# A graph attention loop that weights its gathered features head by head, and an additive loop with longer lags

**Profile.** The page is one execution under the profiler, slowest core; times in us unless marked ns, Lnnn a source line. Parts: engine busy times, 40 slices in busy tenths (PEclk is TensorE's granted clock), DMA queues, the critical chain, the costliest instruction groups (busy, mean ns, idle before and its releaser), DMA issues. The chain is left out here.

```text
span 5709.2 us, 84770 instructions
## 1 busy us (share of the span) xinstructions
PE 3998.9 (70%) x18200; PEld 2343.1 (41%) x18200; DVE 2869.3 (50%) x7918; ACT 1429.6 (25%) x3396; POOL 2960.0 (52%) x2967
## 2 busy tenths in 40 slices
PE   3488593988888822999999999425666666666525
PEld 2232241545555502444444444114555555555401
DVE  7798524333333354555555555554444444444447
ACT  0222202333333302333333333011111111111125
POOL 0000002777777630655555555305888888888810
PEclk9999796788888756999999999565555555555557
DMA  1122242222222202333333333026666666666540
GB/s 31 34 66 65 74 140 51 69 69 69 69 69 68 57 1 62 108 98 96 98 97 98 97 97 91 1 70 129 96 96 95 98 96 95 97 96 95 89 99 12
DMA packets 515407, 447.75 MB, mean 78 GB/s; under 512 B 175623, under 2 KB 430678, under 8 KB 515030
## 3 DMA queue, kind: packets, MB, share of 16 engines
q0 software_dynamic: 180992, 211.97, 20.6%
q1 hardware_dynamic: 334294, 234.52, 15.1%
HBM read 336.65 MB, written 109.55 MB: 78 GB/s over the span
## 5 line engine op out<-in xcount | busy, mean ns | idle before, releaser
L744 POOL DMA_INDIRECT gathered<-table,idx x1088 | 1038.1, 954 | 1633.7 <-DMA idx<-in_src_rows 1128.7
L1282 POOL DMA_INDIRECT sums<-gathered,idx x808 | 1301.6, 1611 | 417.9 <-issue 227.4
L1388 PE MATMUL bank<-zact,att_cells 128*64 128x512 f32 (+1 forms) x1212 | 686.1, 678 | 0.7 <-ACT zact L1449 0.5
L744 POOL DMA_INDIRECT wide<-table,idx x528 | 503.6, 954 | 248.4 <-issue 135.1
L1208 PE MATMUL bank<-msg,gathered 128*128 128x128 f32 x1616 | 418.8, 441 | 262.1 <-DVE msg L1250 262.1
L1494 DVE TENSOR_REDUCE neg_raw<-bank 80x1 f32<-80x512 f32 (+1 forms) x404 | 276.6, 685 | 613.6 <-PE bank L1388 613.6
L1455 ACT ACTIVATE msg<-bank,neg_top 80x512 f32<-80x512 f32 (+1 forms) x404 | 275.7, 682 | 1127.0 <-DVE neg_top L1496 1122.5
L1208 PEld LDWEIGHTS bank<-msg,gathered 128*128 128x128 f32 x1616 | 359.7, 328 | 315.0 <-DVE msg L1250 161.7
L1268 DVE TENSOR_TENSOR idx<-picked,partial 128x4 int32<-128x4 f32 x202 | 33.3, 165 | 802.8 <-DMA sums<-gathered,idx 802.1
L1190 PE MATMUL bank<-w_L_gnn_k2f_W,edge_rows 64*128 64x128 f32 x1616 | 418.8, 438 | 9.9 <-DMA edge_rows<-in_attr_rows 9.9
L1224 ACT COPY gathered<-bank 128x512 f32<-128x512 f32 x202 | 118.2, 585 | 1108.4 <-DMA sums<-gathered,idx 1102.5
(11 more groups left out here) (312 smaller groups left out, 6371.8 us busy)
## 6 DMA issues: line engine op xcount, KB each, us to landing
zact<-in_src_flat SPq DMA_DIRECT2D x202, 256.0 KB, 3.5
dst_row<-local_rows SPq DMA_DIRECT2D x606, 64.0 KB, 2.8
edge_rows<-in_attr_rows SPq DMA_DIRECT2D x202, 128.0 KB
gathered<-table,idx POOLq DMA_INDIRECT x1088, 2.8
sums<-gathered,idx POOLq DMA_INDIRECT x808, 3.6
sums<-wide SPq DMA_DIRECT2D x8, 1600.0 KB
counts<-wide SPq DMA_DIRECT2D x4, 3000.0 KB, 13.0
counts<-fm_ab SPq DMA_DIRECT2D x4, 3000.0 KB, 12.3
```

What stands on the lines that cost most here:

```text
L744: pool.indirect_dma_start(out=g[:, j, :], out_offset=None, in_=table, in_offset=bass.IndirectOffsetOnAxis(ap=k.idx[t.slot][:, j:j + 1], ax ...
L1282: pool.indirect_dma_start(out=k.sums[t.two][j], out_offset=bass.IndirectOffsetOnAxis(ap=k.idx[t.slot][:, j:j + 1], axis=0), in_=out_rows(t ...
L1388: mm = pe.matmul(score_bank(t), a.att[h][:, :], k.zact[t.two][:, h, :], start=False, stop=(h == a.zs - 1))
```

**Old kernel.**

- time, median of 3 runs (lowest to highest): 5712.13 us (5711.93 to 5720.22)
- profiled execution, its time and its span: 5710.95 us, 5709.2 us
- TensorE matmul busy: 3998.9 us (70%)
- GpSimd busy: 2960.0 us (52%)
- VectorE busy: 2869.3 us (50%)
- ScalarE busy: 1429.6 us (25%)
- additive loop, first gather issued: at 961 us
- GAT loop, first gather issued: at 2280 us

**Computes.**

```python
# additive layer: 4 heads of 32
projected = (x @ W).reshape(N, HEADS, OUT_CH)
src, dst = projected[row], projected[col]
scores = jnp.einsum('ehc,hc->eh', jnp.tanh(src + dst), att)
scores = jnp.exp(scores - jnp.max(scores, axis=0, keepdims=True))
out = jax.ops.segment_sum(src * scores[:, :, None], col, num_segments=N)
normalizer = jax.ops.segment_sum(scores, col, num_segments=N)
out = out / jnp.maximum(normalizer, 1e-12)[:, :, None]
...
# GAT layer: 2 heads of 128
xl = (h @ Wl + bl).reshape(n, H, D)
xr = (h @ Wr + br).reshape(n, H, D)
e = jax.nn.leaky_relu(xl[src] + xr[dst], NEG_SLOPE)
alpha = _segment_softmax(jnp.einsum('ehd,hd->eh', e, att), dst, n)
out = jax.ops.segment_sum(xl[src] * alpha[..., None], dst, num_segments=n).mean(axis=1)
```

**Modification.** GAT's `sums` now has the gathered columns of one head and one part as the stationary matrix (128 x 128) and that head's 32 weight columns as the moving one, eight products a tile where there were four of 256 moving columns. The result has features on the partitions, so `copy_sums`, `turn_sums`, their buffers and their semaphores go, and ScalarE copies the sums into `partial`, which VectorE did before. GAT's order on TensorE becomes scores, features, sums, turn_top, turn. In the additive loop the scores stand two turns behind their features instead of one, the turn four instead of three and the sums five instead of four.

```diff
@@ -243,7 +243,6 @@
     k.zact = [k.sb(f"zact{i}", [P, 2, TILE]) for i in range(2)]
 
     k.raised = [k.msg[i][:, :, :].rearrange("p j f -> p (j f)") for i in range(2)]
-    k.tile_rows = [k.sb(f"tile_rows{i}", [k.soft2.cells, HEADS2 * F]) for i in range(2)]
     k.top_cells = [k.sb(f"top_cells{i}", [k.soft2.cells, WIN]) for i in range(2)]
     k.counts = [a[:, :, :].rearrange("p a n -> p (a n)").bitcast(FP16)[:, 0:GROUP * k.cells].rearrange(
         "p (t c) -> p t c", c=k.cells) for a in (k.wide, k.fab)]
@@ -1311,13 +1310,10 @@
         return k.bank[5 if gat else 4 + t.two][:, 0:SUB * cells]
 
     def sum_bank(t):
-        return k.bank[6][0:cells, 0:width] if gat else k.bank[6 + t.two][:, 0:cells]
-
-    def turned_bank(t):
-        return k.bank[7][:, 0:heads * cells]
+        return k.bank[6 if gat else 6 + t.two][:, 0:cells]
 
     def top_bank(t):
-        return k.bank[7][0:heads, 256:256 + WIN]
+        return k.bank[7][0:heads, 0:WIN]
 
     def weights(t):
         return k.edge_rows[t.two][:, 0:SUB * cells].rearrange("p (j c) -> p j c", c=cells)
@@ -1327,7 +1323,7 @@
 
     with Stage(k, name) as st:
         idx_loaded, gathers_begun, rows_loaded = gather_sems(st, DEEP)
-        loads_begun, scores_begun, turns_begun = st.sem("loads_begun"), st.sem("scores_begun"), st.sem("turns_begun")
+        loads_begun, scores_begun, turns_begun, sums_begun = st.sem("loads_begun"), st.sem("scores_begun"), st.sem("turns_begun"), st.sem("sums_begun")
         dst_loaded = [st.sem(f"dst_loaded{i}") for i in range(DEEP)]
         win_loaded = [st.sem(f"win_loaded{i}") for i in range(DEEP)]
         onehot_t_ready, z_ready, slope_ready, act_ready = (st.sem("onehot_t_ready"), st.sem("z_ready"),
@@ -1335,7 +1331,6 @@
         score_ready, top_found, top_ready = st.sem("score_ready"), st.sem("top_found"), st.sem("top_ready")
         raised_ready, turned, weight_ready = st.sem("raised_ready"), st.sem("turned"), st.sem("weight_ready")
         sums_ready, kept = st.sem("sums_ready"), st.sem("kept")
-        copied, sums_turned = st.sem("copied"), st.sem("sums_turned")
         cells_ready, top_turned, top_kept, best = (st.sem("cells_ready"), st.sem("top_turned"),
                                                    st.sem("top_kept"), st.sem("best"))
         with st.block() as block:
@@ -1402,39 +1397,27 @@
                     pe.wait_ge(cells_ready, t.t + 1)
                     wait_count(pe, best, t.t)
                     wait_count(pe, top_kept, t.t)
-                    wait_count(pe, kept, t.t - 1)
                     pe.sem_inc(turns_begun, 1)
                     pe.matmul(top_bank(t), a.own[:, :], k.top_cells[t.two][:, :], start=True,
                               stop=True).then_inc(top_turned, 1)
 
                 def sums(t):
+
                     pe.wait_ge(weight_ready, t.t + 1)
-                    wait_count(pe, copied if gat else kept, t.t if gat else t.t - 1)
+                    wait_count(pe, kept, t.t if gat else t.t - 1)
+                    pe.sem_inc(sums_begun, 1)
                     g = gathered(k, t.slot, width)
-                    if gat:
-                        for j in range(SUB):
-                            mm = pe.matmul(sum_bank(t), weights(t)[:, j, :], g[:, j, :], start=(j == 0),
-                                           stop=(j == SUB - 1))
-                    else:
-                        for j in range(SUB):
-                            mm = pe.matmul(sum_bank(t), g[:, j, :], weights(t)[:, j, :], start=(j == 0),
-                                           stop=(j == SUB - 1))
+                    for j in range(SUB):
+                        for z in range(a.zs):
+                            own = cells // a.zs
+                            mm = pe.matmul(sum_bank(t)[:, z * own:(z + 1) * own], g[:, j, z * F:(z + 1) * F],
+                                           weights(t)[:, j, z * own:(z + 1) * own], start=(j == 0 and z == 0),
+                                           stop=(j == SUB - 1), skip_group_check=True)
                     mm.then_inc(sums_ready, 1)
-
-                def turn_sums(t):
-                    pe.wait_ge(copied, t.t + 1)
-                    wait_count(pe, kept, t.t)
-                    pe.wait_ge(best, min(t.t + 2, k.tiles) if isinstance(t.t, int) else t.t + 2)
-                    pe.sem_inc(turns_begun, 1)
-                    for h in range(heads):
-                        mm = pe.transpose(turned_bank(t)[:, h * cells:(h + 1) * cells],
-                                          k.tile_rows[t.two][:, h * F:(h + 1) * F], k.ident[0:cells, 0:cells])
-                    mm.then_inc(sums_turned, 1)
                 if gat:
-                    over_tiles(pe, k.tiles, [(3, scores), (5, turn_sums), (1, features), (4, sums), (3, turn),
-                                             (3, turn_top)], head=2, ring=DEEP)
+                    over_tiles(pe, k.tiles, [(3, scores), (1, features), (4, sums), (3, turn_top), (3, turn)], head=2, ring=DEEP)
                 else:
-                    over_tiles(pe, k.tiles, [(2, scores), (1, features), (3, turn), (4, sums)], head=2,
+                    over_tiles(pe, k.tiles, [(3, scores), (1, features), (4, turn), (5, sums)], head=2,
                                ring=DEEP)
 
             @block.scalar
@@ -1455,23 +1438,22 @@
                     act.activation(raised(t), score_bank(t), ACT.Exp, bias=k.neg_top[0:cells, bass.ds(t.t, 1)],
                                    accum_out=k.weight_sum[0:cells, bass.ds(t.t, 1)]).then_inc(raised_ready, 1)
 
-                def copy_sums(t):
-                    act.wait_ge(sums_ready, t.t + 1)
-                    wait_count(act, sums_turned, t.t - 1)
-                    act.copy(k.tile_rows[t.two][:, :], sum_bank(t)).then_inc(copied, 1)
-
                 def keep_sums(t):
                     act.wait_ge(sums_ready, t.t + 1)
-                    c = F // heads
-                    for h in range(heads):
-                        m = act.copy(a.partial[h * c:(h + 1) * c, 0, bass.ds(t.t, 1), :].rearrange(
-                            "p t n -> p (t n)"),
-                            sum_bank(t)[h * c:(h + 1) * c, h * stride:h * stride + WIN])
+                    if gat:
+                        m = act.copy(a.partial[:, :, bass.ds(t.t, 1), :].rearrange("p z t n -> p z (t n)"),
+                                     sum_bank(t).rearrange("p (z c) -> p z c", z=heads)[:, :, 0:WIN])
+                    else:
+                        c = F // heads
+                        for h in range(heads):
+                            m = act.copy(a.partial[h * c:(h + 1) * c, 0, bass.ds(t.t, 1), :].rearrange(
+                                "p t n -> p (t n)"),
+                                sum_bank(t)[h * c:(h + 1) * c, h * stride:h * stride + WIN])
                     m.then_inc(kept, 1)
                 if gat:
-                    over_tiles(act, k.tiles, [(3, raise_scores), (1, activate), (4, copy_sums)], head=2, ring=DEEP)
+                    over_tiles(act, k.tiles, [(3, raise_scores), (1, activate), (4, keep_sums)], head=2, ring=DEEP)
                 else:
-                    over_tiles(act, k.tiles, [(2, raise_scores), (1, activate), (4, keep_sums)], head=2, ring=DEEP)
+                    over_tiles(act, k.tiles, [(3, raise_scores), (1, activate), (5, keep_sums)], head=2, ring=DEEP)
 
             @block.vector
             def _(dve):
@@ -1510,22 +1492,16 @@
                 def best_of_nodes(t):
                     at = window_base(k, dve, t)
                     dve.wait_ge(top_turned, t.t + 1)
-                    wait_count(dve, sums_turned, t.t - 1)
                     dve.tensor_copy(k.rows[0:heads, bass.ds(t.t * WIN, WIN)], top_bank(t)).then_inc(top_kept, 1)
                     wait_count(dve, best, t.t)
                     m = k.node_top[:, bass.ds(at, WIN)]
                     dve.tensor_tensor(m, m, top_bank(t), ALU.max).then_inc(best, 1)
 
-                def keep_sums(t):
-                    dve.wait_ge(sums_turned, t.t + 1)
-                    dve.tensor_copy(a.partial[:, :, bass.ds(t.t, 1), :].rearrange("p z t n -> p z (t n)"),
-                                    k.bank[7][:, 0:heads * (cells + stride)].rearrange(
-                                        "p (z c) -> p z c", z=heads)[:, :, 0:WIN]).then_inc(kept, 1)
                 if gat:
-                    over_tiles(dve, k.tiles, [(3, tops), (5, keep_sums), (0, onehots), (1, leaky),
-                                              (3, edge_weights), (3, best_of_nodes)], head=2, ring=DEEP)
+                    over_tiles(dve, k.tiles, [(3, tops), (0, onehots), (1, leaky), (3, best_of_nodes),
+                                              (3, edge_weights)], head=2, ring=DEEP)
                 else:
-                    over_tiles(dve, k.tiles, [(0, onehots), (2, tops), (3, edge_weights)], head=2, ring=DEEP)
```

(1 more changed line is left out.)

**Outcome.** New time over old: 1.0207, so slower.

The kernel got slower: 5831.09 us (8 runs, 5819.37 to 5847.04) against 5712.53 us for the kernel before (8 runs), a ratio of 1.0207 with a 95% interval of 1.0193 to 1.0221. The profiled execution after has a span of 5830.2 us, 121.0 more than before.

| stretch | before, us | after, us | difference |
|---|---|---|---|
| ahead of the additive loop | 961.4 | 961.5 | +0.1 |
| additive loop | 1032.4 | 1070.8 | +38.4 |
| between the loops | 286.4 | 283.3 | -3.1 |
| GAT loop | 1308.7 | 1392.1 | +83.4 |
| behind the GAT loop | 2120.3 | 2122.6 | +2.2 |

The account below looks back on a forecast made before the run. The prediction took TensorE to bound the GAT loop and GpSimd's issues the additive loop. From 5712 us it took 26 gained in GAT and added 10 for stalls and drain: 5696, stated as 5695 us, range 5580 to 5725.

Parts of the forecast that it names:

- The GAT turn gets 0.26 - 0.08 = 0.18 us shorter, of which 0.13 was counted: GAT loop: dropping the turn of the sums saves 0.26 us, sixteen records cost 0.08 more; 0.13 kept for modelled ends.
- The loading of 128 columns limits the product, not its moving columns: GAT sums: a 128-column load comes about every 0.12 us, also with 32 moving columns; sixteen records take 2.02 us.
- 202 x 0.13 = 26 us gained: GAT loop: 0.13 us saved in each of 202 turns, 26 us in all.
- filled with matmuls: GAT loop: TensorE sets the pace, its 6.40 us turn being full of matmuls.
- The rival in which a record's time follows its moving columns (5571 us): GAT sums: load and columns one after the other, sixteen records about 1.45 us; kernel near 5571 us; no own chance.
- Longer lags can't shorten the additive loop, and freed buffers come a turn later: Additive loop: GpSimd's issues set 5.02 us a turn; later sums free gather buffers later; 10 us for stalls and drain.
- The strongest way to slower (about 5735 us): Loads of 0.13 us eat GAT's gain; late buffers cost the additive loop 0.15 us a turn, 30 us; slower 0.20.

**Why the prediction was wrong.**

The forecast was 5695 us, a little faster, with a chance of 0.20 for slower, and the kernel took 5831.09. The main cause of the slowdown is the clock that TensorE is granted in the GAT loop. It fell from 1.00 to 0.90 of full speed and made that loop 83.4 us longer, of 121.0 in all. What brings it down is the form of the sums, sixteen records with 32 moving columns each. With the GAT part of the change alone the kernel took 5795.49 us; with 64 columns and all else equal, the clock was 1.00 and it took 5670.91 us. What inside the chip ties the clock to this form, the runs don't show.

- **The GAT turn gets 0.26 - 0.08 = 0.18 us shorter, of which 0.13 was counted.** Right in kind and somewhat low. At full clock a turn (one pass of the loop, one tile) went from 6.40 to 6.18 us, 0.22 less, and the sixteen records of the sums were busy for 1.97 us where the sum had 2.02.
- **The loading of 128 columns limits the product, not its moving columns.** Right. It was read from the additive loop, where eight loads took 0.97 us with 80 moving columns. 32, 64 and 128 moving columns gave turns of 6.18, 6.20 and 6.25 us, and sixteen loads took 1.86 us each time, 116 ns a load. The Trainium skill, "TensorE: Matmul & The Clock Gate", section "LDWEIGHTS (loading the stationary operand)", says that a load's time goes with its columns, at 1.2 columns a nanosecond. By that, 128 columns are an estimated 107 ns, and the 116 ns of the sums lie close to it. Not every load here follows it: the four of the additive loop's `turn`, also of 128 columns, took 0.34 us, 85 ns a load.
- **"202 x 0.13 = 26 us gained".** This step failed. It multiplied a turn at full clock by the number of turns, as if the full clock of before would stay; the prediction has no term for the clock in GAT. The trace after has turns of 6.2 us and turns of 7.8 us with a stretch at 1.2 GHz inside, in the mean 6.83 us. So the form of the sums saved 0.22 us a turn and the clock took 0.65 us back. The prediction had the turn "filled with matmuls", and it was; that was not enough. In the additive loop, which already had this form of sums, it took the granted clock of 0.83 as given and didn't ask what set it. Whether the form of the sums sets it there too was not tried. The Trainium skill, "TensorE: Matmul & The Clock Gate", under "What's actually happening", lets the clock depend on how busy the engine has lately been. The trace here shows a fall from 1.00 to 0.50 with PE busy in all of the 8 us before it, by records whose ends are modelled. So busy time as the profile counts it doesn't tell; the three kernels with 32, 64 and 128 moving columns do.
- **The rival in which a record's time follows its moving columns (5571 us).** Ruled out by the same turns. It gave the sixteen records 1.45 us, without a working; they took 1.97.
- **Longer lags can't shorten the additive loop, and freed buffers come a turn later.** The direction was right, the size was not: 10 us were put on stalls and a longer drain, and the loop got 38.4 us longer, of which the drain (last gather to last copy) is 0.4. In a ring of six buffers a gather waits for the sums of the tile six back. With the sums four turns behind, those stand two turns back in TensorE's order; with five, only one. Before, half-clock stretches of up to 17 us passed without a real wait. After, the waits reach 1.7 us each, and in such a stretch GpSimd runs at TensorE's 6.32 us a turn instead of its own 5.02. With the sums alone a turn later the kernel took 5742.06 us against 5718.4 and the loop was 24.8 us longer. With the scores alone a turn later the loop was 4.5 us longer, without such waits. About 9 us appear only with the whole change. The mean clock in the loop fell too, from 0.83 to 0.78, and how much of the loss is less slack and how much more time at the half clock stays open.
- **The strongest way to slower (about 5735 us).** It had the additive loss nearly right, 30 us, and nothing of the clock.

**What to carry to other kernels.**

When a product is recast so that its time is set by loading weights, price the turn at both clock levels. Products with 32 moving columns behind loads of 128 lost part of the 2.4 GHz clock here, though the profile showed TensorE busy all the time. Where the loads set the pace, wider moving operands, even useless columns, can cost nearly nothing (0.02 us a turn for 64 columns instead of 32) and bring the clock back: here they turned 1.4% slower into 0.8% faster. And a step that frees a buffer should stand as early as it can, because a spare turn in the ring helps to cover TensorE's half-clock stretches.

**What the runs showed of the hardware that I had not expected.**

- The granted clock of TensorE fell to half in stretches of a few microseconds although the profile showed PE busy without a gap. In 1000 us of the GAT loop the mean was 0.90 with 32 moving columns in the sums, and 1.00 with 64 and with 128.
- Sixteen float32 loads of 128 columns took 1.86 us at full clock whether 32, 64 or 128 columns moved behind each. The records of the products were busy for 1.97, 2.00 and 2.05 us, and with 128 columns the whole turn was only 0.07 us longer than with 32.
- More arithmetic made the kernel faster: by 124.6 us from the 32-column to the 64-column form.
